# Both DMA queues carry half the partitions of every first-needed piece

**Trace summary.** How to read it: one execution, slowest core, us unless ns; L and a number is a source line. 1 busy time by engine, 2 the same in 40 slices (tenths; PEclk the granted TensorE clock), 3 DMA queues, 4 the chain that set the end, 5 groups by cost and what they waited for, 6 DMA issues and landing times.

```text
span 185.1 us, 2808 instructions; the slowest of 8 cores (182.4 to 185.1 us)
## 1 busy us (share of the span) xinstructions
PE 178.1 (96%) x1044; PEld 96.7 (52%) x1044; DVE 137.8 (74%) x260; ACT 72.3 (39%) x130; POOL 89.4 (48%) x108
## 2 busy tenths in 40 slices
PE   7799999999999999999999999999999999999990
PEld 3344444444444599645664564545565755544460
DVE  0476897996872139998898969889979998975133
ACT  0100955922922203023208235153425436356471
POOL 2000994724000000125399836558447977897841
PEclk9999999999999999999999999999999999999998
DMA  4995986970000000000000520305962202011043
GB/s 102 259 313 146 272 268 241 343 328 0 2 4 0 0 0 4 4 0 2 0 0 0 53 50 5 80 4 84 270 172 56 46 14 71 14 60 57 0 170 113
DMA packets 13468, 16.68 MB, mean 90 GB/s; under 512 B 8336, under 2 KB 8592, under 8 KB 13328
## 3 DMA queue, kind: packets, MB, share of 16 engines
q1 hardware_dynamic: 11408, 12.19, 22.7%
q10 hardware_dynamic: 2048, 4.33, 8.2%
HBM read 12.58 MB, written 2.10 MB: 79 GB/s over the span
## 4 chain that ended last, share of the span: by engine, by line
PE 56%; DVE 13%; POOL 10%; DMA 9%; ACT 6%; issue 5%; POOLq 0%; DVEq 0%; ACTq 0%
PE banks L418 24%; PE banks L456 16%; PE banks L550 9%; DMA wg<-k_row 6%; PE banks L574 6%; DMA xT<-xT 3%; POOL xT L1258 3%; ACT xs L781 2%; POOL lnp L1278 2%; POOL low_g_late L1258 2%; DVE sq L981 1%; DVE wvo L886 1%; ACT squares_of L775 1%; POOL wg L1265 1%; POOL wl L1265 1%
## 5 line engine op out<-in xcount | busy, mean ns | idle before, releaser
L456 PE MATMUL banks<-zg 128*128 128x128 f16 (+3 forms) x216 | 25.0, 272 | 0.0
L456 PE MATMUL banks<-zl 128*128 128x128 f16 (+3 forms) x216 | 24.9, 272 | 0.0
L418 PE MATMUL banks<-wvo,xs 128*128 128x512 f16 x96 | 22.0, 379 | 0.1
L525 PE MATMUL banks<-vo,wl 128*128 128x512 f16 x96 | 21.7, 379 | 0.0
L525 PE MATMUL banks<-vo,wg 128*128 128x512 f16 (+2 forms) x120 | 21.6, 336 | 0.0
L418 PE MATMUL banks<-xs,wg 128*128 128x512 f16 x96 | 21.0, 379 | 0.0
L456 PEld LDWEIGHTS banks<-zl 128*128 128x128 f16 x216 | 16.3, 98 | 8.1
L456 PEld LDWEIGHTS banks<-zg 128*128 128x128 f16 x216 | 16.4, 100 | 7.2
L1287 POOL TENSOR_TENSOR norm<-sq,half 128x8 f32<-128x8 f32 x1 | 1.7, 1662 | 33.4 <-DVE sq L981 33.4
L550 PE MATMUL banks<-xT,low_l 128*128 128x512 f32 x32 | 16.0, 656 | 1.0 <-DMA xT<-xT 1.0
L1233 POOL TENSOR_TENSOR rmask<-mask,rn_b 128x896 f32<-128x896 f32 (+6 forms) x7 | 9.7, 1381 | 12.9 <-DVE low_l L1042 8.0
(11 more groups left out here) (156 smaller groups left out, 316.2 us busy)
## 6 DMA issues: line engine op xcount, KB each, us to landing
mask<-adj SPq DMA_DIRECT2D x1, 4096.0 KB, 23.7
xs<-x ACTq DMA_DIRECT2D x1, 2048.0 KB, 11.2
y<-xs SPq DMA_DIRECT2D x7, 256.0 KB, 2.1
low_l<-WlT SPq DMA_DIRECT2D x4, 256.0 KB, 7.6
xT<-xT ACTq DMA_DIRECT2D x4, 256.0 KB, 8.1
xT<-xT ACTq DMA_DIRECT2D x2, 512.0 KB, 11.1
low_l<-Wg_blocks SPq DMA_DIRECT2D x2, 512.0 KB, 6.6
low_l<-Wv SPq DMA_DIRECT2D x2, 512.0 KB, 9.2
```

Source lines behind the costliest of these rows:

```text
L418: last = nc.tensor.matmul(out, left(a, c), right(b, c), start=(n == 0), stop=(n == len(passes) - 1))
L456: last = nc.tensor.matmul(gram[k][:, place], z[k][:, l, c, tokens], z[k][:, r, c, others], start=(c == 0 and n == 0), stop=(c == DC - 1 an ...
L525: last = nc.tensor.matmul(out, left[:, a, j, :], vo[:, b, j, cols], start=(n == 0), stop=(n == len(passes) - 1))
```

**Timings so far.**

| | before |
|---|---|
| time, median of 2 runs | 187.14 us (186.91 to 187.37) |
| profiled execution: time / span of its slowest core | 186.85 / 185.1 us |
| spans of the 8 cores | 182.4 to 185.1 us |
| granted TensorE clock, by core | 0.993 to 0.999 |
| TensorE busy | 178.1 us (96%) |
| VectorE / GpSimd / ScalarE busy | 137.8 / 89.4 / 72.3 us |
| left weights, 256 KB pieces: issue to landing, median | 7.6 us |
| x^T, 256 KB pieces: issue to landing, median | 8.1 us |

**Computes.**

```python
z_l = x @ W_lang.T;  z_g = x @ W_grav.T;  v = x @ W_V.T
zn = z_l / max(norm(z_l), EPS)
A_l = max(zn @ zn.T, 0) * not_eye
A_g = exp(-max(sq + sq.T - 2 * z_g @ z_g.T, 0) / (2 * sigma**2)) * not_eye
K = w_l * row_stochastic(A_l * mask) + (1 - w_l) * row_stochastic(A_g * mask)
y = layernorm(x + (K @ v) @ W_O.T)
```

**Modification.** Each 256 KB piece (128 partitions of 2 KB) of the left weights and of x^T's first half is loaded as two transfers of 64 partitions, partitions 0 to 63 on SyncE's queue and 64 to 127 on ScalarE's. Each queue takes the pieces in pairs: weights chunk 0, x^T chunk 0, weights chunk 1, and so on. Both transfers of a piece raise the same semaphore, so its readers wait for twice the count. ScalarE's queue then carries the second half of x^T as before.

```diff
+        def load_pair(queue, c, part):
+
+            half_of_p = slice(part * P // 2, (part + 1) * P // 2)
+            piece = xT[c * P * BANK:(c + 1) * P * BANK].rearrange("(p n) -> p n", p=P)
+            queue.dma_start(w32[WL][half_of_p, c, :], WlT[c * P:(c + 1) * P, :][half_of_p, :]).then_inc(wl_loaded[c], DMA)
+            queue.dma_start(xT32[half_of_p, 0, c, :], piece[half_of_p, :]).then_inc(x_loaded[c], DMA)
+
         @block.sync
         def _(sp):
             for c in range(DC):
-                sp.dma_start(w32[WL][:, c, :], WlT[c * P:(c + 1) * P, :]).then_inc(wl_loaded[c], DMA)
+                load_pair(sp, c, 0)
...
                 for d in range(DC):
-                    pe.wait_ge(wl_loaded[d], DMA)
-                    pe.wait_ge(x_loaded[d], DMA)
+                    pe.wait_ge(wl_loaded[d], 2 * DMA)
+                    pe.wait_ge(x_loaded[d], 2 * DMA)
...
         @block.scalar
         def _(act):
+            for c in range(DC):
+                load_pair(nc.scalar, c, 1)
 
             for n, (h, c0, c1) in enumerate(x_pieces):
+                if h == 0:
+                    continue
                 start = (h * DC + c0) * P * BANK
                 piece = xT[start:start + (c1 - c0) * P * BANK].rearrange("(p c n) -> p c n", p=P, c=c1 - c0)
                 nc.scalar.dma_start(xT32[:, h, c0:c1, :], piece).then_inc(x_loaded[n], DMA)
...
             def x_top_piece(n):
                 h, c0, c1 = x_pieces[n]
-                dve.wait_ge(x_loaded[n], DMA)
+                dve.wait_ge(x_loaded[n], 2 * DMA if h == 0 else DMA)
...
-                dve.wait_ge(wl_loaded[c], DMA)
+                dve.wait_ge(wl_loaded[c], 2 * DMA)
```

**After the run.** Run time went up by 0.77%.

| | before | after |
|---|---|---|
| time, median of the undisturbed runs | 186.9 us (14 runs) | 188.4 us (3 runs) |
| ratio, with 95% interval | | 1.0077 (1.0040 to 1.0115) |
| profiled execution: time / span of its slowest core | 186.85 / 185.1 us | 187.76 / 185.9 us |
| spans of the 8 cores | 182.4 to 185.1 us | 184.0 to 185.9 us |
| median span of cores 0 to 3 / 4 to 7 | 183.2 / 183.2 us | 185.7 / 184.6 us |

The change made the kernel 0.8% slower, and in the two profiled executions every core's span grew, by 0.7 to 2.9 us.

A forecast was written before the change was run, and what follows sets the result against it. Nearly the whole span is TensorE work, so only a shift of the first matmul counts: 0 minus 0.1 us from levelling, plus 0 to 0.5 us of issue, near nothing; 187.1 us, range 186.3 to 188.0.

The forecast's parts named there:

- low pace: Early matmuls on TensorE: 0.53 us each against 0.43 later; a later start may hold this slower rate longer.
- The last needed byte has the same number of bytes ahead of it, so its landing stays about where it is: First matmul's data: the same 512 KB on two queues, so landing time about unchanged, 0 us.
- The term for the extra issue: One more issue ahead of x^T's half, 0.51 us, hidden if the transfer is slower; summed as 0 to 0.5 us.
- the likeliest case: Whole kernel: near no change, 187.1 us; within 2% given 0.96.
- The two halves level out whichever queue was behind: First pieces of weights and x^T: already landing within 0.1 us of each other, so at most 0.1 or 0.2 us won.
- Its slack was 2.3 us: VectorE's maxima of x, found by 16.37 us, wanted by TensorE at 18.66 us; getting weights earlier gains nothing.
- some 2 us: Second half of x^T on ScalarE's queue: four more issues delay its issue this much, its landing less, at no cost.
- the rival way: Start of the kernel: x^T's halves land 1 us later and the slow matmul rate lasts that much longer, about 188.5 us.

**Why the prediction was wrong.**

The forecast was no measurable change, 187.1 us with 188.0 as the upper end; the kernel became 0.8% slower, 188.4 us.

**The main cause.** With the first pieces in halves, TensorE can start only when four transfers have landed, and each queue has to issue two of them one after the other. The issue of x^T's first piece begins at 0.80 us before; its halves are second in each queue, and their issue begins at 1.41 us. The first real matmul (the first after the warm-up) starts at 6.32 us on average instead of 5.53, on the slowest core at 7.36 instead of 6.38. The runs, all on a second chip, pin this to the halving of the first pieces (of the weights and of x^T): with only these halved the mean start was 6.34 us, with all pieces halved but each tensor on its own queue 6.34, with the full change 6.29, and with the first pieces whole and the others halved 5.53. With only the first pieces halved the time was already 1.0056 (1.0024 to 1.0087) of before, against 1.0052 (1.0019 to 1.0085) for the full change. On the first chip the trace after is of the fastest execution, 0.9 us slower than the one before; the rest of the about 1.5 us between the medians is in executions without a trace. In these the slowest core has a mean granted clock of 0.990 and 0.988, the lowest of its eight, so a longer low pace may be in it; no trace shows it.

**The step that failed: "The last needed byte has the same number of bytes ahead of it, so its landing stays about where it is".** Bytes alone did not set this landing: up to 0.1 us before its first matmul, a core's DMA engines had moved 0.69 to 0.87 MB before the change and 0.71 to 1.16 MB after it (mean 0.77 and 0.90), for the same 0.52 MB that this matmul needs. So later pieces move beside the needed ones, and more of them after the change. The term for the extra issue was 0 to 0.5 us and the likeliest case took almost nothing of it; it measured 0.8 us on the mean of the cores. The later issue is 0.6 us, and the rest comes in the landing; this is a subtraction, as no run delayed the issue of a whole piece by itself. Here are the four transfers of the first pieces on core 0 with the full change (last number: us from issue to landing). Two transfers raise one semaphore, so of each pair the view can tell only when the first 16 counts and when all 32 were there. The weights:

```profile
low_l<-WlT SPq DMA_DIRECT2D x1, 128.0 KB, 2.8
low_l<-WlT ACTq DMA_DIRECT2D x1, 128.0 KB, 3.4
```

and x^T:

```profile
xT<-xT ACTq DMA_DIRECT2D x1, 128.0 KB, 3.3
xT<-xT SPq DMA_DIRECT2D x1, 128.0 KB, 5.8
```

Half of x^T's counts are in after 3.3 us, all of them only after 5.8. The Trainium skill, "DMA: Bandwidth & Descriptors", section "Why a DMA increments its semaphore by 16 and not by 1", says that a transfer is spread over DMA engines that finish independently and that each adds its count only once its own data has landed. The two landings 2.5 us apart agree with that: the matmul waits for the last engine, not for the mean. Why the last counts come so late here, no run shows.

**"The two halves level out whichever queue was behind".** The forecast read on one core that weights and x^T land within 0.1 us of each other. On another, core 7, VectorE read the first weight piece at 5.32 us and TensorE waited for x^T until 6.23, so there was something to level out. It wasn't won: with both halves of each tensor on one queue the start was the same, 6.34 us. The same page, section "SWDGE vs HWDGE vs iDMA", under "Issuing engines are not separate DMA queues", says that transfers of all issuing engines run on the same 16 DMA engines, and that a second issuer saves issue time alone. The runs agree, and the halving spends just that issue time. It moved the gap between the tensors instead of closing it: the weights were ready by 4.1 to 4.4 us on all cores instead of 4.3 to 6.2, and x^T later.

**"Its slack was 2.3 us", and the second half of x^T "some 2 us" later, "inside that slack".** The slack is the time between VectorE finding the maximum of x and TensorE spreading it over the partitions. It was read on core 1, which starts late and is the slowest before. On five other cores TensorE already stood waiting at that point, up to 0.96 us, for the scale of the weights that VectorE works out after that maximum; there the slack was below zero. Behind the doubled issues the second half of x^T was issued some 3.4 us later and not 2, the maximum of x was found 1.26 us later, and four cores waited 1.1 to 1.8 us. These four have spans of 184.4 to 185.1 us, no longer than that of the slowest core before, and the slowest core after, with 185.9 us, doesn't wait there. The run meant to price this wait, with all pieces but the first halved, gave 1.0032 (0.9987 to 1.0077): its cost in time isn't settled.

**The low pace.** The forecast named it: the early matmuls run slowly, and a later start may hold that longer. It was left out of the sum. On the slowest cores it didn't grow: the first 20 matmuls took 10.61 us before and 10.48 after. It came on more cores. With the change three cores instead of one took 10.3 to 10.5 us for the first 20 matmuls where the others took 8.8 to 9.8. Two cores that started at 7.04 and 7.08 us, after the same idle time, took 8.82 and 10.29 us for them, which is 1.5 of the 1.7 us between their spans, so the three longest spans, 185.7 to 185.9 us, contain it, as the longest before (185.1 us) did. The idle time alone doesn't decide it, as these two cores show, and on the second chip a longer warm-up that took the long stretch away left the time at 1.0050, beside 1.0052 without it. There the granted clock fell to 0.81 for a stretch in every kernel traced, and whether the shorter 20 matmuls would gain on the first chip, where it didn't, isn't known.

**Half of the rival way came.** The prediction's way to slower was x^T's halves landing a whole microsecond later, with the low pace held longer too, about 188.5 us. The first half is what happened: x^T's first piece landed at 7.23 us instead of 6.25 and the first matmul came 0.98 us later between the slowest cores. The second half isn't in their traces, where the long form was 0.13 us shorter after; that 188.5 us is so close to the 188.4 us measured is partly luck.

**What to carry to other kernels.**

Splitting the transfer that the first instruction waits for makes that instruction wait for more issues and for the last of more landings; here it cost 0.8 us, and no run showed a gain that pays for it. Before calling a wait hidden, read the slack on every core: the slowest core is slow because it is late, and it shows slack that the others don't have. And where nearly the whole span is one engine's work, take one late point on it (here the start of the second half): span less that point was constant within 0.6 us over all cores of both kernels, which says at once where a change acts. This holds only while the clock does: on the second chip, with its stretches at 0.81, the same difference was 163.8 to 167.2 us.

**What the runs showed of the hardware that was not expected.**

- An issue of 64 partitions took longer than one of 128. The first issue on SyncE's queue with the first pieces whole and the others halved, of 128 partitions:

```profile
0.79 0.40 SPq L368 DMA_DIRECT2D low_l<-WlT  x1
```

  The same with the full change, of 64 partitions, took 0.57 us, and the eight halves of that queue took 5.03 us together on core 0, 0.63 each, against 2.04 us for the four whole pieces before on core 1, 0.51 each. So the halving more than doubled the issue time.
- The granted clock in the records missed the low pace. Core 0 with the full change, a stretch in which its weight loads are 0.86 us apart:

```profile
7.40:10.40 3.00, 3.00 (x4) 1.45 (x5) 2.46 (x4) 1.28 (x1) 0.00 (x0) 1.00 1.10 275
```

  The column reads 1.00. With only the first pieces halved, core 6 had the same pace after 3.46 us of idleness, and there the record shows it:

```profile
9.00:11.00 2.00, 2.00 (x4) 0.74 (x3) 2.00 (x4) 0.00 (x0) 0.00 (x0) 0.50 1.03 282
```

  The spacing of the weight loads is the surer sign. The Trainium skill, "TensorE: Matmul & The Clock Gate", section "Part 1: The HAM clock gate (the "warmup" mystery)", says that the number of slow first matmuls differs from run to run of one kernel. Here it differed between cores of one execution: cores 2 and 6 of the full change, equal in start and idle time, took 10.29 and 8.82 us for the first 20.
- Chips differ more than the change: the kernel before took 186.9 us on one and 190.6 us on the other. On the other the granted clock of the traced kernels fell to 0.81 for stretches of some 15 to 32 us between 11 and 55 us. The stretches went by pairs of cores and not by the whole chip: with the full change they began at 23 us on cores 0 and 1, 14 on 2 and 3, 15 to 16 on 4 and 5, and 13 on 6 and 7.
